# Decoder megakernel on eight cores: weight-rounding pieces regrouped and moved behind the expert pairs, masked attention reordered between its two tiles

## The edit

The list `ROUNDING` goes chunk by chunk (all six pieces of chunk 0, then of chunk 1, and so on). In the expert pairs only the last five pairs (28 to 32) are followed by a piece each; the other 31 pieces are placed by new counts in the stages of layer 1. The FFN's first matmul waits for four chunks, the first matmul with the down weights for all six. In the masked attention TensorE transposes queries and keys of tile 0 ahead of the projection of tile 1, scores tile 0 ahead of tile 1's transposes and values, and both products with the values follow the last transposes. ScalarE and VectorE follow that order; ScalarE copies tile 1's keys ahead of its queries. The small matmuls on zeros (`keep_warm`) between these steps are fewer.

```diff
-ROUNDING = [(what, c) for c in range(FCHUNKS) for what in ("exponent", "step")]
-ROUNDING += [(what, c) for c in range(FCHUNKS) for what in ("add", "subtract", "test", "guard")]
-ROUND = dict(xT=16, v=(20, 20), probs=23, y=26, q_xT=28, probs1=32, add=36)
+ROUNDING = [(what, c) for c in range(FCHUNKS) for what in ("exponent", "step", "add", "subtract", "test", "guard")]
+IN_FIRST = 2 * DC * FFN // WCOLS
+ROUND = dict(xT=10, v=(14, 14), probs=16, y=18, q_xT=25, probs1=31, add=36, down=36)
...
-WARM1 = dict(xT=24, qkv=2, scores=2, probs=4, y=3, yT=7, ...)
+WARM1 = dict(xT=24, qkv=2, scores=2, probs=(4, 4, 3, 0), yT=7, ...)
 # TensorE, masked attention
-            for u in TILE:
-                keep_warm(WARM1["qkv"], 5)
-                pe.wait_ge(S.a_xT, TILES + u + 1)
-                causal_in(u, 0, 2 * D, S.a_qkv_ps)
-                if u:
-                    causal_qkT(u - 1)
-                causal_in(u, 2 * D, 3 * D, S.c_v_ps)
-            causal_qkT(TILES - 1)
-            for u in TILE:
-                keep_warm(WARM1["scores"], 5)
-                pe.wait_ge(S.a_qkT, TILES + u + 1)
+            def causal_scores(u):
+                pe.wait_ge(S.a_qkT, TILES + 2 * u + 1)
                 pe.wait_ge(S.a_v, TILES + u + 1)
                 scores(u, TILES + u + 1, mbias)
+            keep_warm(WARM1["qkv"], 5)
+            pe.wait_ge(S.a_xT, TILES + 1)
+            causal_in(0, 0, 2 * D, S.a_qkv_ps)
+            causal_in(0, 2 * D, 3 * D, S.c_v_ps)
+            causal_qkT(0)
+            pe.wait_ge(S.a_xT, TILES + 2)
+            causal_in(1, 0, 2 * D, S.a_qkv_ps)
+            causal_scores(0)
+            causal_qkT(1)
+            causal_in(1, 2 * D, 3 * D, S.c_v_ps)
+            keep_warm(WARM1["scores"], 5)
+            causal_scores(1)
             for u, h in HALVES:
-                if (u, h) == (1, 1):
-                    attend(0, 1, vbc, HD + 1)
-                keep_warm(WARM1["probs"], 5)
+                keep_warm(WARM1["probs"][2 * u + h], 5)
                 probs_T(u, h, S.a_sub, count(1, u, h), S.a_pt_ps)
-            keep_warm(WARM1["y"], 5)
+            attend(0, 1, vbc, HD + 1)
             attend(1, 1, vbc, HD + 1)
 # TensorE, FFN
+                    if (m, k) == (0, 0):
+                        pe.wait_ge(S.f_ready, FCHUNKS)
...
-            pe.wait_ge(S.f_ready, FCHUNKS)
+            pe.wait_ge(S.f_ready, IN_FIRST)
 # ScalarE, masked attention (head_keys split into one_head_key for j = 2, 3)
-            for u in TILE:
-                opT_copy(u, S.a_qkT_ps, TILES + u + 1, S.a_qkT, 0, 4)
-                act.wait_ge(S.a_qkT, TILES + u + 1)
-                head_keys(u)
+                if u == 0:
+                    opT_copy(u, S.a_qkT_ps, TILES + 1, S.a_qkT, 0, 4)
+                    act.wait_ge(S.a_qkT, TILES + 1)
+                    head_keys(u)
+            act.wait_ge(S.a_qkT_ps, TILES + 2)
+            copy(opT[1][:, 2:4].rearrange("p c q -> p (c q)"), psW[1][:, D:2 * D]).then_inc(S.a_qkT, 1)
+            act.wait_ge(S.a_qkT, TILES + 2)
+            one_head_key(1, 2)
+            act.wait_ge(S.c_v_ps, TILES)
+            copy(opT[1][:, 0:2].rearrange("p c q -> p (c q)"), psW[1][:, 0:D]).then_inc(S.a_qkT, 1)
+            one_head_key(1, 3).then_inc(S.a_kbd_act, 1)
 # VectorE, expert pairs
-                if p > FFN_PAIR:
-                    round_to(min(p - FFN_PAIR, 2 * FCHUNKS))
+                if p >= PAIRS - AHEAD:
+                    round_to(p - (PAIRS - AHEAD) + 1)
 # VectorE, masked attention
                 round_to(ROUND["v"][u])
-            for u, h in HALVES:
-                less_max(o, u, h, S.a_s_ps, count(1, u, h), S.a_sub)
+                less_max(o, 0, u, S.a_s_ps, count(1, 0, u), S.a_sub)
+            for h in range(2):
+                less_max(o, 1, h, S.a_s_ps, count(1, 1, h), S.a_sub)
...
+            round_to(ROUND["down"])
```

More of the change, by code:

```diff
@@ L66 @@
 WARM = dict(xT=2, qkv=10, probs=(6, 2, 2, 1, 4), y=6, yT=5, cross=3, qT=3, xy=1, xprobs=3, xout=28, route=2, rt=2, lg=6, gu=5)
-WARM1 = dict(xT=24, qkv=2, scores=2, probs=4, y=3, yT=7, out=3, q_xT=20, q=3, lprobs=(2, 2, 0, 0), m_xT=20, ffn=5)
+WARM1 = dict(xT=24, qkv=2, scores=2, probs=(4, 4, 3, 0), yT=7, out=3, q_xT=20, q=3, lprobs=(2, 2, 0, 0), m_xT=20, ffn=5)
 FFN_LOAD = {FFN_PAIR + 2 * c: c for c in range(FCHUNKS)}
@@ L894, in _, with one_head_key @@
             fold_in("qkv")
+            def one_head_key(u, j):
+                k4 = opT[u][:, 2:4].rearrange("p c (b s) -> p (c b) s", s=SEQ)
+                return copy(kq[u].rearrange("p (k h s) -> p k h s", k=4, s=SEQ)[:, :, j], k4, scale=mask16[:, j:j + 1])
             def head_keys(u):
[L898 to L901, removed]
+                one_head_key(u, 2)
+                one_head_key(u, 3).then_inc(S.a_kbd_act, 1)
             for u in TILE:
```

## The program it belongs to

```python
def _L1_attn_ref(x, w_project, w_out):           # 16 heads of 16, sequences of 64
    q, k, v = split(x @ w_project.T)
    att = q @ k.T / sqrt(16)
    att = where(causal, -1e9, att)
    return softmax(att) @ v @ w_out.T

def _quantized_matmul(x, w, scale):
    wq = w.astype(float8_e4m3fn).astype(x.dtype)
    return (x @ wq) * scale

# _L1_ffn_ref: H = 256, I = 768
gate = silu(_quantized_matmul(x, gate_w, gate_scale))
up = _quantized_matmul(x, up_w, up_scale)
return _quantized_matmul(gate * up, down_w, down_scale)
```

## Baseline

| | us |
|---|---|
| median of 3 runs (lowest, highest) | 227.51 (227.44, 227.72) |
| the profiled execution's own time | 228.33 |
| span of its slowest core (all cores 223.7 to 226.4) | 226.4 |
| TensorE busy | 202.5 (89%) |
| VectorE busy | 172.2 (76%) |
| ScalarE busy | 121.4 (54%) |
| GpSimd busy | 60.5 (27%) |

### Its profile

One profiled execution on the slowest core, in us unless ns is written; L12 is line 12 of the kernel. 1 busy time (PEld: TensorE's weight loads), 2 busy tenths in 40 slices (PEclk: granted clock), 3 DMA queues, 4 the chain that ended last, 5 costly groups with the idle time before them and its releaser, 6 DMA issues.

```text
span 226.4 us, 4864 instructions; the slowest of 8 cores (223.7 to 226.4 us)
## 1 busy us (share of the span) xinstructions
PE 202.5 (89%) x1837; PEld 151.2 (67%) x1837; DVE 172.2 (76%) x388; ACT 121.4 (54%) x285; POOL 60.5 (27%) x89
## 2 busy tenths in 40 slices
PE   0179999999899897999999998898899999999993
PEld 0135778885357384888888886685456668888481
DVE  2598739888849689968898999985769943896464
ACT  2555386345494267898887775434275213364171
POOL 4106069001051303433444333332130010340100
PEclk9999999999999999999999999999999999999999
DMA  6999899941003505999999830000000000000001
GB/s 129 200 204 171 250 270 312 363 131 60 0 0 103 224 4 140 283 346 267 291 315 291 257 116 3 1 3 0 0 0 3 0 4 0 0 3 0 0 0 49
DMA packets 14392, 27.15 MB, mean 120 GB/s; under 512 B 2528, under 2 KB 7456, under 8 KB 13856
## 3 DMA queue, kind: packets, MB, share of 16 engines
q1 hardware_dynamic: 14080, 25.78, 40.0%
q10 hardware_dynamic: 288, 1.05, 1.4%
HBM read 26.56 MB, written 0.26 MB: 118 GB/s over the span
## 4 chain that ended last, share of the span: by engine, by line
PE 53%; DVE 24%; issue 8%; ACT 5%; DMA 4%; POOL 3%; SPq 1%; POOLq 0%; DVEq 0%; ACTq 0%
PE PS L603 11%; PE PS L629 6%; PE PS L353 5%; PE PS L366 5%; DMA wreg<-l0w_dram 4%; DVE wreg L1235 4%; PE PS L708 3%; PE PS L396 3%; PE PS L772 2%; PE PS L403 2%; PE PS L665 2%; PE PS L479 2%; DVE hid L1517 2%; DVE wreg L1491 2%; PE PS L716 2%
## 5 line engine op out<-in xcount | busy, mean ns | idle before, releaser
L603 PE MATMUL PS<-xT_hi,wreg 128*128 128x256 f16 x264 | 48.3, 273 | 0.0
L1180 POOL TENSOR_TENSOR hid<-hid 128x256 f16<-128x256 f32 x33 | 27.9, 846 | 50.1 <-ACT hid L796 50.1
L603 PE MATMUL PS<-xT_lo,wreg 128*128 128x256 f16 x132 | 36.0, 273 | 0.0
L366 PE MATMUL PS<-zeros 128*128 128x512 bf16 x113 | 33.8, 392 | 0.0
L1235 DVE SCALAR_TENSOR_TENSOR wreg<-stage,wreg 128x768 f16<-128x768 f32 x33 | 31.2, 950 | 0.0
L629 PE MATMUL PS<-wreg,hid 128*128 128x256 f16 x198 | 28.4, 273 | 2.9 <-POOL hid L1180 2.0
L603 PEld LDWEIGHTS PS<-xT_hi,wreg 128*128 128x128 f16 x264 | 25.8, 98 | 3.2 <-issue 0.2
L796 ACT ACTIVATE wreg<-stage 128x768 f16<-128x768 f32 x33 | 27.3, 835 | 0.1
L796 ACT ACTIVATE hid<-hid 128x256 f16<-128x256 f32 x37 | 15.4, 416 | 18.4 <-DVE hid L1522 17.2
L629 PEld LDWEIGHTS PS<-wreg,hid 128*128 128x128 f16 x198 | 17.9, 98 | 8.5 <-POOL hid L1180 4.7
L1224 DVE TENSOR_REDUCE st<-PS 128x8 f32<-128x512 f32 x16 | 11.0, 685 | 12.6 <-PE PS L469 6.4
(11 more groups left out here) (215 smaller groups left out, 393.1 us busy)
## 6 DMA issues: line engine op xcount, KB each, us to landing
stage<-experts_dram SPq DMA_DIRECT2D x33, 384.0 KB, 5.8
wreg<-ffn_w_dram SPq DMA_DIRECT2D x6, 384.0 KB, 6.0
wreg<-wq_dram SPq DMA_DIRECT2D x2, 1024.0 KB, 9.1
wreg<-woT_dram SPq DMA_DIRECT2D x2, 1024.0 KB, 15.8
wreg<-l0w_dram SPq DMA_DIRECT2D x4, 256.0 KB, 7.8
wreg<-wkcqT_dram SPq DMA_DIRECT2D x8, 128.0 KB, 5.1
kq<-picks_dram ACTq DMA_DIRECT2D x2, 512.0 KB, 7.1
wreg<-wqrT_dram SPq DMA_DIRECT2D x4, 192.0 KB, 6.8
```

Of the source, the lines that this page charges most:

```text
L366: pe.matmul(PS[:, bank, :].rearrange("p (a n) -> p a n", a=2), zeros[:].bitcast(BF16)[:, 0:P], rep(zeros[:].bitcast(BF16), 2), start=True, ...
L603: last = pe.matmul(ps_gu[s][:, TOK * h:TOK * h + TOK], w16[:, w + off:w + off + P], xT[:, c], start=(k == 0), stop=(k == 5))
L1180: pool.tensor_tensor(b_lo[p % 2], b_h[p % 2], b_hi[p % 2], ALU.subtract).then_inc(S.h_lo, 1)
```

## On the chip

The kernel now needs 1.7% less time.

| | before | after |
|---|---|---|
| median of 4 runs, us | 227.62 (227.44 to 227.74) | 223.75 (223.65 to 224.06) |
| ratio, 95% interval | | 0.9833 [0.9816, 0.9850] |
| span of the slowest core, us | 226.4 | 221.6 |
| TensorE / VectorE busy, us | 202.5 / 172.2 | 199.0 / 169.6 |
| chain that ended last: TensorE / VectorE | 53% / 24% | 65% / 15% |

A forecast was written before the change was run, and what follows sets the result against it. The prediction had VectorE set the pace of expert pairs 19 to 28, and TensorE without the pieces. From 227.5 us it took 3.1 (pairs) and 1.0 (masked attention), added 0.1 given back: 223.5 us, between 222.4 and 225.0.

The forecast's parts named there:

- The pairs go back to TensorE's pace, worth 3.1 us: Expert pairs 19 to 32: without the rounding pieces they follow at 2.08 us instead of 2.63, saving 3.1 us.
- The pieces left behind pairs 28 to 32 fit into VectorE's slack: Last expert pairs: the five remaining rounding pieces stand where no weights are split and fit into VectorE's slack.
- Tile 0 is scored nearly 2 us earlier, and the last subtraction of the masked attention gains 0.8 us: Masked attention: VectorE starts tile 0's maxima sooner, tile 1's scores come no earlier, last subtraction gains about 0.8 us.
- Tile 0's product with the values hides under ScalarE's last exponential, so that the attention gains 1.0 us in all: Masked attention: the 1.13 us product runs during the last exponential; with earlier scoring the second product ends 1.0 us sooner.
- About 0.1 us is given back by the pieces behind the loop: After the loop: 31 pieces instead of 24; idle before latent scores takes seven, those around latent output cost 0.1 us.
- The way to the other side, pieces of 1 us each behind the loop, for 228.5 us: Behind the loop: ten moved pieces at 1 us, uncovered by waits, return some 5 us; 228.5 us, slower chance 0.03.

## Review

### Why the prediction was right, and the term that was mis-sized

The main cause of the measured 3.9 us is the expert pairs. A rounding piece behind the weight split of every pair from 19 to 27 made VectorE the slowest engine there, at 2.60 us a pair against TensorE's 2.08; with the pieces gone the stretch from pair 18 to pair 32 fell from 32.26 to 29.05 us. The pieces were that slow because each ran into a subtraction of GpSimd: with all of them left in the same pairs, but ahead of the weight split, the stretch took 29.26 us. With the rounding moved alone and the attention as before, that stretch took 29.03 us and the kernel 0.984 [0.979, 0.989] of the time before; with the attention reordered alone it took 32.26 us and the kernel 0.9960 [0.9942, 0.9978].

**The pairs go back to TensorE's pace, worth 3.1 us.** Right: 3.21 us. The prediction read the lag behind the undisturbed pace at pair 32. That was the right place: at pair 28 the kernel before stood 4.9 us behind that pace (147.41 against 142.5), but the last four pairs, which split no weights, followed each other at 1.64 us and made up 1.7 us of it. The excess of each pair times their number would have overstated the gain by more than half.

**Why the pieces cost so much.** The prediction took the 1 us of a piece as given. Nearly half of it was a collision, and that half is nearly all by which a pair exceeded TensorE's pace (0.48 of 0.52 us). The same instruction takes 0.55 us where GpSimd is idle; in the pairs that split weights it started 0.26 us into GpSimd's subtraction and took 1.03 us. With the piece only moved ahead of the weight split, all twelve still in the same pairs, each took 0.55 us, a pair took VectorE 2.13 us, and the kernel went from 227.88 to 225.08 us (0.9877 [0.9853, 0.9901]), with 29.26 us from pair 18 to 32. So 3.0 of the 3.2 us were the collision's, as far as the end is concerned, and what the change did by taking the pieces out could nearly have been had by swapping two calls. The Trainium skill, SBUF — State Buffer, section "SBUF: two separate sides", says that VectorE and GpSimd share a pair of ports as an exclusive lock, taken by a VectorE operation in a two-port mode or, against a GpSimd operation that reads SBUF, by one with two SBUF inputs, and that whoever comes second is blocked until the first has finished. The traces agree in both directions: 1.03 instead of 0.55 us on VectorE when GpSimd was first, 1.34 instead of 0.67 us on GpSimd when VectorE's weight split was first.

**The pieces left behind pairs 28 to 32 fit into VectorE's slack.** Right: VectorE still waits 0.33 to 0.73 us for ScalarE ahead of every pair's first product there.

**Tile 0 is scored nearly 2 us earlier, and the last subtraction of the masked attention gains 0.8 us.** Mis-sized: 1.6 and 0.57 us. Counted from the add of the experts' sum, VectorE's first maximum came 1.6 us earlier (12.42 to 10.81 us), but the last subtraction ended at 17.24 instead of 17.81 us. The last subtraction in the kernel before, and then in the kernel after:

```profile
173.64 0.69 DVE L1226 TENSOR_TENSOR E<-PS,st 128x512 f32<-128x512 f32 x1
```

```profile
169.02 0.69 DVE L1238 TENSOR_TENSOR E<-PS,st 128x512 f32<-128x512 f32 x1
```

The prediction had tile 1's scores come no earlier than before. They came 0.2 us later (13.19 to 13.37 us), because they wait for VectorE's copy of tile 1's values, and TensorE now makes these values last, behind tile 0's scores and tile 1's transposes. In the kernel after their matmuls end at 164.71 us and the copy starts at 164.75; VectorE's next maximum waits for the scores:

```profile
163.68 1.03 PE L665 MATMUL PS<-proj,opT 128*128 128x256 f32 x4
...
165.32 0.59 PE L462 MATMUL PS<-mbias 64*128 64x512 bf16 x2 [0.39 <-DVE qkv L1552]
```

```profile
164.75 0.42 DVE L1552 COPY qkv<-PS 128x256 f32<-128x256 f32 x1
...
166.97 0.69 DVE L1236 TENSOR_REDUCE st<-PS 128x8 f32<-128x512 f32 x1 [0.47 <-PE PS L469]
```

Without these 0.2 us the gain would have been 0.75 us, by an estimate from these rows, which is the forecast.

**Tile 0's product with the values hides under ScalarE's last exponential, so that the attention gains 1.0 us in all.** This is the term that was mis-sized: the attention gained 0.67 us. Of these, 0.57 us are the earlier last subtraction and 0.10 us lie between it and the second reciprocal (2.85 us before, 2.75 us after), for which the forecast left 0.2 us. The product does hide there (the exponential runs from 170.46 to 171.06 us, the products from 170.35 to 172.41), but that brings little. With the product put back ahead of the last transposes, the attention took 20.13 us, 0.14 us more than with it behind them: the transposes then start 0.8 us later, but only one product is left behind them instead of two, which returns 0.65 us.

**About 0.1 us is given back by the pieces behind the loop.** Nothing was: the latent attention took 28.66 us instead of 28.76 with VectorE busy 5 us longer in it. The pieces filled waits, above all that ahead of the latent maxima, which went from 4.69 to 1.04 us. The 0.1 us gained belongs to the rounding, since with the rounding moved alone the latent attention took 28.67 us and with the attention reordered alone 28.77 us; why it became shorter stays open.

**The way to the other side, pieces of 1 us each behind the loop, for 228.5 us.** It did not come about. GpSimd works little there (5.13 us of the 28.66 us of the latent attention, against 11.83 of 29.05 us in the pairs), and eight of the ten exponent and step pieces that moved took 0.54 to 0.56 us. One took 1.28 us, beside GpSimd's multiplication of tile 0's keys, and that fell into a wait. Whether pieces of 1 us would have cost time there, no run shows.

The terms miss in both directions: the attention brought 0.33 us less than forecast, the pairs 0.11 us more, and the pieces behind the loop gained 0.10 us where 0.1 us was to be given back. The errors nearly cancel, and so the total came out at 4.0 us forecast for 3.96 us in the stretches and 3.87 us timed. That the sum of 223.5 us lies so near the measured 223.75 is in this part luck; the 3.1 us of the pairs is not.

### What to carry to other kernels

When an instruction of VectorE takes twice as long in one stage as in another, lay GpSimd's timeline beside it before moving work away: swapping two calls so that the two engines' long operations no longer meet, or meet with the waiting engine off the critical path, can bring nearly the whole gain (here 3.0 of 3.2 us). A filler, that is work that belongs to a later stage and is put into a pipelined loop, was free here where the engine's work stayed under the pace of the slowest engine on an average of a few iterations: one piece of 1.03 us in four pairs cost nothing, and one in every pair cost half a microsecond each. To size such a term, carry the undisturbed pace to the last iteration and subtract, since iterations behind the fillers catch up: 4.9 us of lag at pair 28 had become 3.2 us at pair 32.

### What the runs showed of the hardware

- VectorE's 128x768 32-bit scalar operation in SBUF takes 0.55 us alone and 1.03 us if it starts 0.26 us into a GpSimd subtraction. The 128x768 addition of two SBUF tensors takes 0.95 us alone and 1.42 us in the same place. The weight split took 0.95 us in every pair, whichever order; there it was GpSimd that waited (0.87 and 1.34 us instead of 0.67).
- In these collisions the engine that started later paid (VectorE with 1.03 us for 0.55, GpSimd with 1.34 us for 0.67), so that the order of two calls on one engine decided which of the two was slowed.
- The cores of one execution reach pair 18 up to 2.8 us apart (118.94 to 121.70 us in the kernel before), but from there to the second latent add each stretch takes the same time on all eight within 0.02 us, in the kernel before and in the kernel after.
